# The last layer's experts, on all tokens or on tokens sorted by their expert

## The diff under test

The last layer's experts are computed on tokens sorted by expert. VectorE ranks the 4096 pairs of a token and an expert into 48 tiles of 128 rows, each tile owned by one expert. GpSimd writes the rows of `xn` to their places in DRAM with 32 indirect moves. TensorE, ScalarE and VectorE work through 12 units of four tiles, with weights picked by an offset read from the owners; the queue of SyncE loads the rows and stores the results, and GpSimd fetches the results with 32 indirect moves. VectorE then adds them, times their gates, to the shared expert's output, which is computed first, before the Mamba streams. The sorted rows are held in the space of `xnT`. The bias of the mixer's output is added to `xn` after the scatter. The weights are packed anew (gate and up of one expert side by side, 128 columns), and the DRAM rows of layer 3 are zeroed at the start with those of the other layers. The shared expert's SiLU is made from a tanh, in two VectorE operations.

```diff
-SORTED = {1: (8, 2, [list(range(NT))]), 2: (8, 1, [list(range(0, TPB)), list(range(TPB, NT))])}
+SORTED = {1: (8, 2, [list(range(NT))]), 2: (8, 1, [list(range(0, TPB)), list(range(TPB, NT))]),
+          3: (16, 4, [list(range(NT))])}
...
+def pe_narrow_units(k, m, n):
+    pe, V, U = k.pe, m.V, m.units[n]
+    offsets = {}
+    weights_of = lambda tile: slice(0, P) if k.counting else bass.ds(offsets[tile], P)
+    def turn_rows(j):
+        u = unit(m, n, j)
+        bank = k.banks.take(pe, (m.name, "xT", u), m.act, "xT", u)
+        for c, (slot, lo, hi) in enumerate(chunk_uses(m, n)):
+            if lo == j * V:
+                pe.wait_ge(m.loaded[slot], k.value((m.name, "loaded", n, c)))
+        for v, tile in enumerate(unit_tiles(m, j)):
+            mm = turn(k, bank[:, QUARTERS[v]], xs_slot(m, n, tile))
+        mm.then_inc(*m.pe.up("xs_turned", u))
+    def gate_up(j):
+        u = unit(m, n, j)
+        bank = k.banks.take(pe, (m.name, "gu", u), m.dve, "h", u)
+        pe.wait_ge(*m.act.at("xT", u))
+        for v, tile in enumerate(unit_tiles(m, j)):
+            mm = matmul(k, bank[:, QUARTERS[v]], m.xT[u % 2][:, QUARTERS[v]], m.w1[:, weights_of(tile)], start=(v == 0))
+        mm.then_inc(*m.pe.up("gu", u))
+    def turn_hidden(j):
+        u = unit(m, n, j)
+        bank = k.banks.take(pe, (m.name, "hT", u), m.act, "hT", u)
+        pe.wait_ge(*m.dve.at("h", u))
+        for v in range(V):
+            mm = turn(k, bank[0:64, QUARTERS[v]], m.h[u % 2][:, 64 * v:64 * v + 64])
+        mm.then_inc(*m.pe.up("h_turned", u))
+    def down(j):
+        u = unit(m, n, j)
+        bank = k.banks.take(pe, (m.name, "out", u), m.act, "out", u)
+        pe.wait_ge(*m.act.at("hT", u))
+        for v, tile in enumerate(unit_tiles(m, j)):
+            mm = matmul(k, bank[:, QUARTERS[v]], m.hT[u % 2][0:64, QUARTERS[v]], m.w3[0:64, weights_of(tile)], start=(v == 0))
+        mm.then_inc(*m.pe.up("down", u))
+    pe.wait_ge(*m.dve.at("owners", n))
+    for j in range(U + LATE):
+        if j >= 2:
+            down(j - 2)
+        if 1 <= j <= U:
+            turn_hidden(j - 1)
+        if j == 0:
+            turn_rows(0)
+        if j < U:
+            for tile in unit_tiles(m, j):
+                if not k.counting:
+                    offsets[tile] = pe.e.value_load(m.offset[0:1, tile:tile + 1], min_val=0, max_val=(m.E - 1) * P)
+            gate_up(j)
+        if j + 1 < U:
+            turn_rows(j + 1)
+        yield 1
+def act_narrow_units(k, m, n):
+    act, U = k.act, m.units[n]
+    def rows(j):
+        u = unit(m, n, j)
+        if u >= 2:
+            act.wait_ge(*m.pe.at("gu", u - 2))
+        act.wait_ge(*m.pe.at("xs_turned", u))
+        act.e.activation(m.xT[u % 2], k.banks.see((m.name, "xT", u)), ACT.Copy).then_inc(*m.act.up("xT", u))
+    for j in range(U + LATE):
+        if j >= 2:
+            u = unit(m, n, j - 2)
+            if u >= 3:
+                act.wait_ge(m.stored[u % 3], k.value((m.name, "stored", u - 3)))
+            act.wait_ge(*m.pe.at("down", u))
+            act.e.activation(m.out[u % 3], k.banks.see((m.name, "out", u)), ACT.Copy).then_inc(*m.act.up("out", u))
+        if 1 <= j <= U:
+            u = unit(m, n, j - 1)
+            if u >= 2:
+                act.wait_ge(*m.pe.at("down", u - 2))
+            act.wait_ge(*m.pe.at("h_turned", u))
+            act.e.activation(m.hT[u % 2][0:64, :], k.banks.see((m.name, "hT", u))[0:64, :], ACT.Copy).then_inc(*m.act.up("hT", u))
+        if j == 0:
+            rows(0)
+        if j < U:
+            u = unit(m, n, j)
+            if u >= 2:
+                act.wait_ge(*m.pe.at("h_turned", u - 2))
+            act.wait_ge(*m.pe.at("gu", u))
+            gate = split(k.banks.see((m.name, "gu", u)), 4)[:, :, 0:64]
+            act.e.activation(split(m.h[u % 2], 4), gate, ACT.Tanh, scale=0.5).then_inc(*m.act.up("tanh", u))
+        if j + 1 < U:
+            rows(j + 1)
+        yield 1
+def dve_narrow_units(k, m, n):
+    dve, U = k.dve, m.units[n]
+    for j in range(U + LATE):
+        if j < U:
+            u = unit(m, n, j)
+            h, bank = split(m.h[u % 2], 4), split(k.banks.see((m.name, "gu", u)), 4)
+            dve.wait_ge(*m.act.at("tanh", u))
+            dve.then(dve.e.scalar_tensor_tensor(h, h, 1.0, bank[:, :, 0:64], ALU.add, ALU.mult))
+            dve.e.scalar_tensor_tensor(h, bank[:, :, 64:128], 0.5, h, ALU.mult, ALU.mult).then_inc(*m.dve.up("h", u))
+        yield 1
...
     all_xnT(k, dve, 3)
-    for t in range(NT):
-        last = dve.step(dve.e.tensor_tensor(k.xn[:, t, :], k.xn[:, t, :], weight(k, "m3_opb"), ALU.add))
-    dve.after(last)
...
-    if m.d:
-        dve.wait_ge(*forward.dve.at("mixed"))
+    dve.wait_ge(*(forward.dve.at("mixed") if m.d else ffn.dve.at("with_bias")))
...
+def ffn3_plan(k):
+    m = sorted_plan(k, "ffn", 3, 16, P, 4, NT)
+    w = dense_plan(k, "dense", 3, 1, m.out[0:2], None, tanh=True)
+    w.w1, w.w2, w.w3 = weight(k, "f3_sgate"), weight(k, "f3_sup"), weight(k, "f3_sdown")
+    m.shared = w
+    m.h, m.hT = [a.f32(256) for _ in range(2)], [a.f32(512) for _ in range(2)]
+    m.w1, m.w3 = weight(k, "f3_gu"), weight(k, "f3_dn")
+    m.idx_e, m.source = weight(k, "idx16"), lambda t: k.xn[:, t, :]
+    rows = k.xnT.rearrange("p (j d) -> p j d", d=P)
+    m.xs_in_xnT, m.chunk, m.xs = True, [4], [rows[:, 0:8, :]]
+    m.back = [[[rows[:, 8 + 2 * i + s, :] for s in range(2)] for i in range(4)]]
+    return m
+FFN3_WAIT = 8
+GATHER3_STEPS = 3
+def pe_ffn3(k, m):
+    pe, E = k.pe, m.E
+    bank = k.banks.take(pe, (m.name, "lg", 0), m.dve, "lg", 0)
     all_xnT(k, pe, 3)
     for t in range(NT):
+        mm = matmul(k, bank[:, E * t:E * t + E], k.xnT[:, t * P:(t + 1) * P], weight(k, "f3_rt"))
+    mm.then_inc(*m.pe.up("lg", 0))
+    yield from pe_sorted_places(k, m, 0)
     for i in range(NBLK):
+        yield from pe_dense(k, m.shared, i)
+    yield from some(FFN3_WAIT)
+    yield from pe_narrow_units(k, m, 0)
+    yield from some(GATHER3_STEPS + NT)
+    yield 1
+def act_ffn3(k, m):
+    act = k.act
+    yield from act_sorted_places(k, m, 0)
     for i in range(NBLK):
+        yield from act_dense(k, m.shared, i)
+    yield from some(FFN3_WAIT)
+    yield from act_narrow_units(k, m, 0)
+    yield from some(GATHER3_STEPS + NT)
     for i in range(NBLK):
+        g = k.g[:, i * TB:(i + 1) * TB, :]
+        act.wait_ge(*m.dve.at("combined", i * TB + TB - 1))
+        act.e.activation(g, g, ACT.Silu).then_inc(*m.act.up("gated", i))
+    yield 1
+def dve_ffn3(k, m):
+    dve, E = k.dve, m.E
+    dve.wait_ge(*m.pe.at("lg", 0))
+    te = lambda v: v.rearrange("p (t e) -> p t e", e=E)
+    dve.e.tensor_tensor(te(m.lg), te(k.banks.see((m.name, "lg", 0))[:, 0:E * NT]), again(weight(k, "f3_rb"), NT),
+                        ALU.add).then_inc(*m.dve.up("lg", 0))
+    dve.wait_ge(*m.dve.at("lg", 0))
+    yield from dve_sorted_places(k, m, 0)
+    for i in range(NBLK):
+        yield from dve_dense(k, m.shared, i)
+    yield from some(FFN3_WAIT)
+    dve.wait_ge(m.scattered[0], 16 * 2 * NT)
+    for i in range(NBLK):
+        g = slice(i * TB, (i + 1) * TB)
+        ins = dve.e.tensor_tensor(k.xn[:, g, :], k.xn[:, g, :], again(weight(k, "m3_opb"), TB), ALU.add)
+    ins.then_inc(*m.dve.up("with_bias"))
+    yield from dve_narrow_units(k, m, 0)
+    yield from some(GATHER3_STEPS)
+    yield from dve_sorted_combine(k, m, 0)
+    yield 1
+def pool_ffn3(k, m):
+    yield from some(FFN3_WAIT + m.units[0] + LATE)
+    yield from some(GATHER3_STEPS - 1)
+    yield from pool_gather(k, m, 0)
+    yield 1
+    yield 1
+FIRST3_STEPS = 11
...
-    interleave((pe_prepare3(k, L.p, L.R), 1), (first_steps(ffn, 8), 1))
+    interleave((pe_prepare3(k, L.p, L.R), 1), (first_steps(ffn, FIRST3_STEPS), 1))
     interleave(*[(behind(pe_mamba(k, m), 2 * n), 1) for n, m in enumerate(L.d)], (ffn, 0.5))
...
     pool_close(k, 2)
-    interleave(*[(behind(pool_mamba(k, m), 2 * n), 1) for n, m in enumerate(L.d)])
+    pool_scatter(k, L.f, 0)
+    interleave(*[(behind(pool_mamba(k, m), 2 * n), 1) for n, m in enumerate(L.d)], (pool_ffn3(k, L.f), 0.5))
```

More of the change, by code:

```diff
@@ L62, in layout @@
     k.end(2)
-    for name, cols in (("m3_nw", 1), ("m3_zdt", 130), ("m3_xbc", 384), ("m3_cwf", 12), ("m3_cwb", 12),
+    for name, cols in (("m3_nw", 1), ("upto16", 256), ("m3_zdt", 130), ("m3_xbc", 384), ("m3_cwf", 12), ("m3_cwb", 12),
                        ("m3_cbf", 3), ("m3_cbb", 3), ("m3_dtbf", 2), ("m3_dtbb", 2), ("m3_alogf", 2),
@@ L66, in layout @@
                        ("m3_opw", P), ("m3_opb", P),
-                       ("f3_rt", 16), ("f3_rb", 16), ("f3_gate", 9 * P), ("f3_up", 9 * P),
-                       ("f3_down", 9 * P), ("f3_sel", 8 * P)):
+                       ("f3_rt", 16), ("f3_rb", 16), ("f3_gu", 16 * P), ("f3_dn", 16 * P),
+                       ("f3_sgate", P), ("f3_sup", P), ("f3_sdown", P)):
         k.add(name, cols)
@@ L373, in sp_program @@
         sp_sorted(k, layers[2].f, n)
+    sp_sorted(k, layers[3].f, 0)
```

(82 more changed lines are left out.)

## What the kernel has to compute

```python
def moe(flat):                                   # flat: [2048, 128]
    scores, idx = top_k(flat @ router_w.T + router_bias, 2)
    scores = softmax(scores)
    combine = zeros((N, 16)).at[arange(N)[:, None], idx].add(scores)
    up, gate = einsum('nd,kde->nke', flat, up_proj), einsum('nd,kde->nke', flat, gate_proj)
    hidden = silu(gate) * up                     # 16 experts x 64
    out = einsum('nk,nkd->nd', combine, einsum('nke,ked->nkd', hidden, down_proj))
    return out + (silu(flat @ sh_gate.T) * (flat @ sh_up.T)) @ sh_down.T

xn = layernorm(x)
s = xn' + mamba_forward_and_backward(rmsnorm(xn)) @ op_w.T + op_b    # xn' is xn
x = x + s * silu(moe(xn))
```

## Baseline

| | |
|---|---|
| median of 3 executions | 1948.1 us (1947.52 to 1950.66) |
| the profiled execution | 1956.95 us, span 1955.5 us |
| TensorE matmul busy | 1374.2 us, 70% of the span |
| VectorE busy | 1092.8 us, 56% |
| ScalarE busy | 720.2 us, 37% |
| GpSimd busy | 332.9 us, 17% |
| mean granted TensorE clock | 0.81 of full speed |
| TensorE's share of the chain of work that ended last | 37% |

### Its profile

The page is one execution under the profiler, slowest core; times in us unless marked ns, Lnnn a source line. Parts: engine busy times, 40 slices in busy tenths (PEclk is TensorE's granted clock), DMA queues, the critical chain, the costliest instruction groups (busy, mean ns, idle before and its releaser), DMA issues.

```text
span 1955.5 us, 24780 instructions
## 1 busy us (share of the span) xinstructions
PE 1374.2 (70%) x8846; PEld 882.7 (45%) x8846; DVE 1092.8 (56%) x3052; ACT 720.2 (37%) x1632; POOL 332.9 (17%) x440
## 2 busy tenths in 40 slices
PE   4388548598663577778778888963972665796795
PEld 4165446487663333433343444422541333463363
DVE  4755665334555667766555466631325656666677
ACT  2355423343111234454523444560431123343342
POOL 0032252411453100000021000023003000230132
PEclk9689777799886678798968899985995756897698
DMA  9000000210013000000100000001100000000000
GB/s 308 0 1 1 1 1 19 62 47 20 22 28 137 7 1 1 1 1 1 44 14 20 20 13 13 9 22 33 33 23 18 1 0 1 1 1 0 1 1 22
DMA packets 44567, 46.44 MB, mean 24 GB/s; under 512 B 3744, under 2 KB 40864, under 8 KB 43168
## 3 DMA queue, kind: packets, MB, share of 16 engines
q1 hardware_dynamic: 38240, 35.41, 5.5%
q0 software_dynamic: 4096, 8.40, 1.5%
q10 hardware_dynamic: 2112, 1.05, 0.2%
HBM read 28.32 MB, written 16.52 MB: 23 GB/s over the span
## 4 chain that ended last, share of the span: by engine, by line
PE 37%; DVE 21%; ACT 8%; issue 3%; POOL 2%; DMA 0%; POOLq 0%; ACTq 0%; DVEq 0%
PE banks L327 31%; PE banks L331 4%; DVE weights L2371 3%; DVE arena L940 3%; ACT arena L2449 2%; DVE arena L2055 1%; PE banks L2294 1%; ACT arena L852 1%; POOL sorted L1615 1%; ACT arena L1984 1%; POOL xn L1632 1%; ACT weights L2301 1%; DVE arena L1836 1%; DVE arena L1839 1%; DVE arena L949 1%
## 5 line engine op out<-in xcount | busy, mean ns | idle before, releaser
L327 PE MATMUL banks<-arena 128*128 128x128 f32 (+5 forms) x3274 | 434.3, 331 | 66.9 <-POOL arena L1388 25.7
L327 PEld LDWEIGHTS banks<-arena 128*128 128x128 f32 (+3 forms) x3274 | 322.8, 189 | 152.2 <-issue 97.7
L327 PE MATMUL banks<-weights 128*128 128x128 f32 (+12 forms) x1418 | 269.8, 345 | 20.2 <-DVE weights L2371 5.8
L327 PE MATMUL banks<-arena,weights 128*32 128x512 f32 (+11 forms) x1204 | 177.1, 506 | 99.4 <-DVE arena L919 50.1
L331 PE MATMUL banks<-weights,arena 128*128 128x128 f32 (+1 forms) x688 | 132.0, 303 | 125.0 <-DVE arena L949 73.3
L327 PE MATMUL banks<-weights,arena 128*128 128x128 f32 (+4 forms) x1200 | 195.1, 316 | 20.1 <-ACT arena L883 8.5
L327 PEld LDWEIGHTS banks<-weights 128*128 128x128 f32 (+5 forms) x1418 | 131.2, 151 | 169.4 <-issue 123.6
L2371 DVE TENSOR_REDUCE weights<-banks 128x1 f32<-128x512 f32 (+5 forms) x344 | 184.0, 596 | 33.5 <-PE banks L327 33.2
L2449 ACT ACTIVATE arena<-banks 128x512 f32<-128x512 f32 x288 | 153.6, 605 | 87.8 <-PE banks L327 87.1
L327 PEld LDWEIGHTS banks<-weights,arena 128*128 128x128 f32 (+2 forms) x1200 | 148.2, 182 | 77.5 <-issue 38.6
L331 PEld LDWEIGHTS banks<-weights,arena 128*128 128x128 f32 (+1 forms) x688 | 86.6, 154 | 160.5 <-issue 103.2
(11 more groups left out here) (372 smaller groups left out, 1833.6 us busy)
## 6 DMA issues: line engine op xcount, KB each, us to landing
arena<-w_in SPq DMA_DIRECT2D x2, 2048.0 KB, 9.5
sorted<-s SPq DMA_DIRECT2D x2, 1472.0 KB, 21.1
results<-arena SPq DMA_DIRECT2D x46, 64.0 KB, 1.5
sorted<-s SPq DMA_DIRECT2D x1, 2560.0 KB, 25.4
arena<-sorted SPq DMA_DIRECT2D x5, 512.0 KB, 4.3
results<-arena SPq DMA_DIRECT2D x20, 128.0 KB, 1.8
xnT<-sorted SPq DMA_DIRECT2D x10, 256.0 KB, 3.0
weights<-w_in SPq DMA_DIRECT2D x1, 2148.5 KB, 13.2
```

The source lines that it names most:

```text
L327: return k.pe.e.matmul(out, lhsT, rhs, start=start, stop=stop, skip_group_check=True)
```

## Expected

Last layer, about 465 us, bound by TensorE in chunk stretches and by waits coupling the engines in convolutions. Plus 8, minus 35, plus 22, minus 3, minus 20 sum to minus 28: 1920 us, 8 in 10 between 1888 and 1960.

## Timing with the edit

Run time went up by 0.85%.

The changed kernel takes 1965.1 us (median of 4; 1963.0 to 1966.4) and the kernel before 1947.8 us (median of 4; 1946.8 to 1950.7). The ratio is 1.0085, with a 95% interval of 1.0068 to 1.0103: slower by 0.85%.

What follows compares the result with a forecast made beforehand.

Steps and rivals of the forecast that it cites:

- TensorE is full in the chunk stretches and no engine is in the convolutions: Last layer: TensorE busy 59.7 of 60 and 68.0 of 70 us in chunks; in convolutions VectorE 28.7, TensorE 29.2 of 50.
- Net, TensorE loses 54 us of work and VectorE 34: Last layer: TensorE drops 167 us and gains 113; VectorE drops 72 us and gains 38.
- The ranking lengthens the preparation by 8 us: Preparation of the last layer: ranking is a serial string and adds 8 us.
- With no experts beside them the first convolutions shrink by 35 us: First convolutions, 110 us: they run with no experts beside them, minus 35 us.
- The scatter of 40 us costs nothing, as GpSimd is still free: First convolutions: the 40 us scatter fits under them, as GpSimd first works for Mamba at 1617.
- The first chunks grow by 22 us, as a unit is heavier than a chunk: First chunks: a 7 us unit replaces a 4.6 us chunk per step over some 10 steps, plus 22 us.
- The second convolutions: minus 3: Second convolutions of the last layer: 3 us shorter.
- The second chunks lose 20 us: Second chunks: nine chunks, 41 us of TensorE, go, but gathers meet GpSimd, busy 27 of 70 us; minus 20 us.
- Ten of the sixteen tiles are gathered after the last Mamba step, 25 us, as long as the chunks that ended there: End of the last layer: about ten tiles' gathers take 25 us, equal to the chunks that ended there before.
- The strongest way to the other side: Second chunks stall on gathers in GpSimd's order, gather tail grows 20 us: 1965 us; slower by over 0.2% given 0.20.

## Afterwards

### Why the prediction was wrong

The main cause of the loss: in the stretch where the 12 units run beside Mamba's first chunks, each unit's load of sorted rows was issued behind an older unit's store, too late by about 2 us, and TensorE, the fullest engine there, waited nine times, 20.1 us in all, and then ran at a lower clock. With that load issued one store earlier and nothing else altered, the stretch took 96.6 us instead of 136.3, and the kernel 1922.4 us, 0.984 of the time before the change, where the change as made stood at 1.0085.

The prediction was 1920 us, 28 us faster; the kernel became 17 us slower. Two steps of its sum failed. It put the wait for the sorted rows at nothing, and that wait with the clock behind it cost 39.7 us. It took 35 us off the first convolutions, where the traces show 7 to 10. A third error, a unit of the experts priced at twice its cost, hid part of the first. Its steps, in its order:

- *TensorE is full in the chunk stretches and no engine is in the convolutions.* This held: TensorE was busy 89.5 of 102.7 us and 79.9 of 85.7 us in the two chunk stretches before, and 33.2 of 65.0 in the first convolutions.
- *Net, TensorE loses 54 us of work and VectorE 34.* VectorE's busy time in the last layer fell by 35.6 us (287.6 to 252.0). TensorE's fell by 49.4 us (325.8 to 276.4) in the change as made and by 72.9 (to 252.9) once its waits were gone. The sum priced the 128-column matmuls that it added by the mean of a row, 0.3 us, but such a mean counts the overlap of matmuls that follow each other. What it took away it priced by the busy time of the rows, in which the same 320 matmuls count 49.5 us, 0.155 each. Eight of them in a row take 1.15 us, and a unit's whole work, with its rows in time, 1.15, 0.60, 1.16 and 0.63, so 3.5 us and not 7.
- *The ranking lengthens the preparation by 8 us.* It did not: 117.1 us before, 116.5 after.
- *With no experts beside them the first convolutions shrink by 35 us.* This step failed. The forecast's stretch of 110 us reaches back to about the first product of a convolution on VectorE, at 1578.4 us before and 1584.8 after; counted so, it went from 103.8 to 94.1 us. From GpSimd's first Mamba operation on it went from 65.0 to 57.6, and in that part of the kernel before VectorE ran only two chunks' operations (two, two and one of the three passes, 3.5 us):

```profile
L2924 DVE SCALAR_TENSOR_TENSOR weights<-weights,banks 128x512 f32<-128x512 f32 x2 | 1.4, 690 | 0.5 <-ACT weights L2900 0.5
L2927 DVE TENSOR_TENSOR weights<-weights,banks 128x512 f32<-128x512 f32 x2 | 1.4, 690 | 0.1
L2931 DVE TENSOR_TENSOR weights<-weights,banks 128x512 f32<-128x512 f32 x1 | 0.7, 689 | 0.0
```

One more chunk ran in the rest of the 103.8 us, and twelve in the chunk stretch behind. How much of the experts lies beside a stretch was taken from the woven order's step numbers and could have been counted in the trace.
- *The scatter of 40 us costs nothing, as GpSimd is still free.* This held: the 32 moves ran from 1541.5 to 1581.8 us, and GpSimd's first Mamba operation came at 1621.3.
- *The first chunks grow by 22 us, as a unit is heavier than a chunk.* The stretch grew by 33.6 us, but this step failed in its cause. The units' work made it shorter: minus 6.1 us with the loads in time. The load order, which the sum did not have, added 39.7. It could be read in the kernel: two slots of one unit each, a load for each unit, and a queue that alternates load and store in strict order.
- *The second convolutions: minus 3.* They shrank by 10.1 us.
- *The second chunks lose 20 us.* They lost 13.6. The gathers beside them were named as the limit, and with the 32 gathers left out the stretch is another 19.9 us shorter.
- *Ten of the sixteen tiles are gathered after the last Mamba step, 25 us, as long as the chunks that ended there.* The closing stretch stayed nearly the same, 23.2 us after and 21.6 before, but not for this reason: 28 of the 32 gathers ran before GpSimd's last Mamba product, and the four behind it took 4.7 us. The chunks of the kernel before had ended ahead of that stretch too: VectorE's last pass for one began at 1933.88 us, where the stretch begins.

The strongest way to the other side was given as gathers that stall the second chunks and lengthen the tail, with 1965 us. The time is the measured one, the mechanism is not. The gathers did fill GpSimd, but that stretch was faster than before, and the tail grew by 1.6 us. That the kernel with the loads one store earlier takes 1922.4 us, close to the 1920 forecast, is luck as well. Its last layer is 36.2 us shorter than before: 0.5 in the preparation, 7.4 in the first convolutions, 6.1 in the first chunks, 10.1 in the second convolutions and 13.7 in the second chunks, with 1.6 longer at the close. The forecast had plus 8, minus 35, plus 22, minus 3, minus 20 and nothing.

Not all of the measured 17 us lies in the last layer. There the profiles differ by 3.5 us, and the last layer began 4.7 us later after the change. The rest is in the profiled execution of the kernel before, which took 1956.95 us where its median is 1947.8. Two profiles with the old last layer have it at 455.4 and 452.5 us, so the 3.5 us are themselves no surer than some 3 us. In all four profiles with the new last layer it began between 1501.6 and 1507.6 us, in the two with the old one at 1498.3 and 1500.1. So some 5 us may belong to the change ahead of the last layer. About 2 of them are there before layer 1 moves its first sorted row, at 324.8 to 325.5 us in the four and at 323.0 and 323.2 in the two. The kernel before with the added rows zeroed is one of the two, so the zeroing does not explain them (its time was 0.9997 of before, 0.9967 to 1.0028), and their cause stays open.

### What to carry to other kernels

When a loop gets a load and a store on one queue, write down for each load which store stands ahead of it, in which step that store can go, and in which step the load is wanted; two buffers do not help a load that is not issued. Price that wait where the fullest engine takes it, and add what TensorE loses on its clock after it: here the nine waits were 20.1 of the 39.7 us. Before crediting a stretch with work taken out of it, count in the trace how much of that work ran there. Price a run of short matmuls by the length of the run and not by the mean of a row.

### What the runs showed of the hardware

With a wait of 1.5 to 2.6 us in every 10, TensorE's granted clock over the stretch was 0.75, where it was 0.92 with the waits gone. Behind each of the first seven waits it fell from the 2.4 GHz level to the 1.2 GHz level (0.50 from 1715.80 to 1719.00 us) and came back in the work behind it (1.00 from 1719.20 to 1723.50); from 1777.2 us, behind the eighth, it stayed at 0.50 for the last 38 us. The same instructions show it (four Mamba matmuls 1.06 us early in the unit, eight matmuls 1.15 us at its end, the latter as long as without waits). The Trainium skill, on the page TensorE: Matmul & The Clock Gate, section "HAM oscillation — how this bites in real kernels", describes a kernel that waits for a DMA at each tile and begins each tile at the lower clock. The trace agrees: behind the wait that ended at 1715.80 us the work began at 0.50, and the 557 matmuls took 103.6 us of busy time with the waits and 79.6 without.

A load of 256 KB took 3.0 us from issue to landing (median of the 22 such loads after the change), and the units that waited for one waited 2.2 us in the mean. The Trainium skill, on the page DMA: Bandwidth & Descriptors, section "Anatomy of one DMA — SWDGE (gpsimd) path", puts a fixed part of about 2.0 us on each DMA of GpSimd's path and the rest on bytes; an estimate from its fit is 2.6 us for this size, and these loads, from SyncE's queue, took 0.4 us more.

An indirect move of 128 rows of 512 bytes holds GpSimd for 0.95 to 1.0 us and 0.3 us more until the next can start. Before the change the engine was free for 57 of 86 us in the second chunks; 28 of the 32 gathers went into that stretch, and leaving all 32 out shortened it by 19.9 us.
